# Rounding the feed-forward product to its high part: VectorE or ScalarE

### What does this kernel compute?

```python
def _layer(x, wqkv, qs, ksc, wo, lg, lb, w1, b1, w2, b2):
    ...
    q, k = rotary_xpos(l2norm(q) * qs, l2norm(k) * ksc)
    x = x + local_attention(q, k, v) @ wo
    h = shift_token(x)
    h = layernorm(h) * lg + lb
    h = h @ w1 + b1                      # 256 -> 2 x 682
    a, g = jnp.split(h, 2, axis=-1)
    h = a * jax.nn.gelu(g, approximate=False)
    x = x + h @ w2 + b2
```

### What was edited?

The high part of the product is no longer made by VectorE's `tensor_copy` behind its own product, but by an activation with `Copy` on ScalarE, which waits for the product. ScalarE gets the step `("f", "up")`, which the shared list has already: for the first two tiles it lies between the exponentials of the first window of scores, for the other four beside the steps `("a", "pv")` and `("a", "tt")`.

```diff
@@ scalar engine
+                def f_up(it, m):
+                    act.wait_ge(hid_done.sem, hid_done.at(it, m + 1))
+                    act.activation(hidT[0][:, m, :], hid[:, m % 2, :], ACT.Copy).then_inc(hid_hi.sem, 1)
+
...
-                                ("a", "pt"): prob_chunk, ("f", "hn"): f_hn, ("f", "ft"): f_ft, ("f", "gate"): lambda it, m: f_gate(it, m, layer),
+                                ("a", "pt"): prob_chunk, ("f", "hn"): f_hn, ("f", "ft"): f_ft, ("f", "gate"): lambda it, m: f_gate(it, m, layer), ("f", "up"): f_up,
@@ vector engine
                     dve.scalar_tensor_tensor(out=hid[:, m % 2, :], in0=bank[:, m % 2, :], scalar=b1[:, layer, m:m + 1], in1=gelu[:, m % 2, :],
                                              op0=ALU.add, op1=ALU.mult).then_inc(hid_done.sem, 1)
-                    dve.wait_ge(hid_done.sem, hid_done.at(it, m + 1))
-                    dve.tensor_copy(hidT[0][:, m, :], hid[:, m % 2, :]).then_inc(hid_hi.sem, 1)
```

### Where does the old version spend its time?

How to read it: one execution, slowest core, us unless ns; L and a number is a source line. 1 busy time by engine, 2 the same in 40 slices (tenths; PEclk the granted TensorE clock), 3 DMA queues, 4 the chain that set the end, 5 groups by cost and what they waited for, 6 DMA issues and landing times.

```text
span 1312.2 us, 19023 instructions
## 1 busy us (share of the span) xinstructions
PE 1091.4 (83%) x6614; PEld 784.9 (60%) x6618; DVE 836.4 (64%) x2160; ACT 627.4 (48%) x1353; POOL 457.3 (35%) x355
## 2 busy tenths in 40 slices
PE   5558889898888788887879889898898898898967
PEld 4436445444453343566668677686686686686756
DVE  4636786777776757436756658569538659558533
ACT  3212455455445346634643744645635635637521
POOL 3320320220121310313733735527515527528412
PEclk8867799889997898787889999899898999999979
DMA  4022113123115120021000000200110100100000
GB/s 124 13 59 47 26 45 50 41 62 61 25 45 120 17 56 33 1 81 41 32 1 16 33 1 16 81 19 15 46 65 16 49 1 16 48 16 33 1 33 16
DMA packets 25959, 49.38 MB, mean 38 GB/s; under 512 B 6289, under 2 KB 17041, under 8 KB 25873
## 3 DMA queue, kind: packets, MB, share of 16 engines
q1 hardware_dynamic: 18960, 39.88, 11.8%
q10 hardware_dynamic: 6912, 8.39, 1.9%
HBM read 27.02 MB, written 8.39 MB: 27 GB/s over the span
## 4 chain that ended last, share of the span: by engine, by line
PE 55%; DVE 16%; ACT 12%; POOL 7%; issue 5%; SPq 1%; DMA 1%; POOLq 0%; ACTq 0%; DVEq 0%
PE bank L1561 10%; PE bank L1562 9%; PE bank L1563 9%; PE bank L1810 5%; PE bank L1575 5%; PE bank L1732 4%; PE bank L1699 4%; DVE nmax L1309 3%; PE bank L1800 3%; POOL rnorm L825 2%; PE bank L1792 2%; ACT prob L1044 2%; SPq L621 1%; PE bank L1652 1%; ACT L1044 1%
## 5 line engine op out<-in xcount | busy, mean ns | idle before, releaser
L992 ACT ACTIVATE p<-bank 128x512 f32<-128x512 f32 x256 | 146.1, 594 | 106.4 <-PE bank L1719 104.5
L1309 DVE TENSOR_REDUCE nmax<-bank 128x1 f32<-128x512 f32 x256 | 167.9, 682 | 42.9 <-PE bank L1699 42.2
L843 POOL TENSOR_TENSOR prob<-prob,erec 128x512 f32<-128x512 f32 (+1 forms) x128 | 120.8, 946 | 156.6 <-DVE erec L1429 154.5
L825 POOL TENSOR_TENSOR rnorm<-sumsq_f,half_neg 128x16 f32<-128x16 f32 x32 | 92.9, 2902 | 230.4 <-DVE sumsq_f L1381 230.4
L1699 PE MATMUL bank<-kstack,qstack 48*128 48x512 f32 x256 | 122.5, 525 | 54.4 <-DVE nmax L1309 38.7
L1699 PEld LDWEIGHTS bank<-kstack,qstack 48*128 48x128 f32 x256 | 47.4, 201 | 142.2 <-DVE nmax L1309 92.7
L1719 PE MATMUL bank<-qstack,kstack 50*128 50x512 f32 x256 | 123.9, 525 | 0.6 <-ACT p L992 0.6
L761 POOL TENSOR_TENSOR vareps<-meanvar,ln_eps 128x4 f32<-128x4 f32 x16 | 3.2, 200 | 286.4 <-DVE meanvar L1148 286.3
L1800 PE MATMUL bank<-identx,prob 128*128 128x128 f32 x448 | 67.8, 290 | 36.4 <-ACT probT L2028 21.6
L1561 PE MATMUL bank<-wqkv_hi,hT_hi 128*128 128x512 f32 x192 | 82.2, 428 | 12.2 <-DVE hT_lo L1139 6.9
L1561 PE MATMUL bank<-fT_hi,w_hi 128*128 128x512 f32 x192 | 86.4, 450 | 5.1 <-DVE gelu L1515 3.4
(11 more groups left out here) (261 smaller groups left out, 2907.8 us busy)
## 6 DMA issues: line engine op xcount, KB each, us to landing
kstack<-kpT_hi SPq DMA_DIRECT2D x64, 64.0 KB, 2.3
qstack<-qpT_hi SPq DMA_DIRECT2D x64, 64.0 KB, 2.3
y_in<-stream SPq DMA_DIRECT2D x8, 512.0 KB, 4.5
r<-stream SPq DMA_DIRECT2D x8, 512.0 KB, 3.2
wqkv_raw<-in_wqkv SPq DMA_DIRECT2D x2, 1536.0 KB, 8.1
w_raw<-in_w SPq DMA_DIRECT2D x2, 1536.0 KB, 6.3
xb<-in_x ACTq DMA_DIRECT2D x4, 512.0 KB, 4.1
cb<-in_ctx ACTq DMA_DIRECT2D x4, 512.0 KB, 5.1
```

The lines of the kernel that those rows point to most:

```text
L825: pool.tensor_tensor(rnorm[:], sumsq_f[:], half_neg[:], ALU.pow).then_inc(rnorm_done.sem, 1)
L843: pool.tensor_tensor(prob[:, c, :, lo:], prob[:, c, :, lo:], erec[:, n, :].unsqueeze(2).to_broadcast([P, 2, 2 * P - lo]), ALU.mult).then_i ...
L992: act.activation(p1[:, n % XRING, (k % XG) * SEQ:(k % XG + 1) * SEQ], bank[:, 5 + k % 2, :], ACT.Exp).then_inc(p1_done.sem, 1)
L1309: dve.tensor_reduce(nmax1[:, qt, col:col + 1], bank[:, 3 + i % 2, :], X_AXIS, ALU.max, negate=True).then_inc(nmax1_done.sem, 1)
```

### What were the times without the change?

| | before |
|---|---|
| median of three runs | 1319.89 us (1307.41 to 1322.6) |
| the profiled execution's own time | 1313.99 us |
| its span | 1312.2 us |
| TensorE matmul busy | 1091.4 us (83%) |
| VectorE busy | 836.4 us (64%) |
| ScalarE busy | 627.4 us (48%) |
| GpSimd busy | 457.3 us (35%) |
| the chain that ended last | TensorE 55%, VectorE 16%, ScalarE 12%, GpSimd 7%, issue 5% |
| high parts `hidT_hi` on VectorE | 48, median 428 ns, longest 2684 ns |
| low parts `hidT_lo` on GpSimd | 48, median 1283 ns |

### What was predicted before the run?

The prediction took GpSimd's queue to pace the first windows and TensorE the later ones. From 1319.9 us it took off 3.5 us for GpSimd's pace, rounded to 1316 us, with a range of 1300 to 1326.

### Did it help?

The kernel now needs 0.59% less time.

The changed kernel takes 1311.72 us (median of 20 runs, 1296.23 to 1323.13), the kernel before 1319.16 us (median of 20, 1307.41 to 1327.38). The ratio is 0.9941 with a 95% interval of 0.9914 to 0.9968: a small gain of 4 to 11 us, clear of the noise.

A forecast was written before the change was run, and what follows sets the result against it.

The forecast's parts named there:

- GpSimd's pace: Interleaved batches: GpSimd runs faster once VectorE's casts no longer run beside its addition; about 3.5 us gained.
- the 3.5 us that the sum had: Seven interleaved batches: the gain taken, about 3.5 us, out of 4.9 us if the casts cost GpSimd the whole 0.70 us.
- the slowed addition: First window: GpSimd's addition r took 2.60 us beside both casts, against 1.90 us for qk of the same size.
- a wait that it had ruled out: First window: VectorE was said not to set the pace, so an earlier or 0.2 us later high part moves nothing.
- that discount: Seven interleaved batches: the step from 4.9 us to about 3.5 us of gain, given without a reason.
- VectorE does not set the pace there: First window: GpSimd's own queue delays the low part to 737.12, and ScalarE's next gelu waits for it until 738.43.
- the later windows would neither gain nor lose: Later windows: TensorE is the chain and the tightest copy just fits, so nothing was added.
- The copy of qT for the last window: Last tile: ScalarE's qT copy would end near 768.3, before the scores needing it start at 768.55; nothing added.
- under 1 us for the slower copies: Last feed-forward, running alone: slower copy lengthens the low part's path about 0.2 us for each of three tile pairs.
- The feared loss: All 48 ScalarE copies of 0.6 us on the chain: 28.8 us more, 1349 us; slower by over 2% given 0.06.

### Why the prediction came out as it did

**The main cause.** The change gains because VectorE's cast of the product, SBUF to SBUF, no longer collides with GpSimd's elementwise instructions in the first window of each of the seven interleaved batches. From the start of GpSimd's residual addition to the third gelu, which waits for GpSimd's first low part, those batches took 44.7 us before and 39.2 us after. With the unread cast put back on VectorE beside ScalarE's copy it was 46.0 us, and the part of the program in which the change acts, its second half, took 694.3 us, as before (694.9) and not 688.6 as in the changed kernel. With VectorE making the high part from PSUM by a longer instruction it was 39.3 us; with 14 more casts it was 58.3 us, and the kernel slower (ratio to before 1.0067, 1.0031 to 1.0103).

**That the gain is GpSimd's pace and that the kernel would be slightly faster: right.** The forecast was 1316 us from 1319.9, a ratio of 0.997; measured were 1311.72 against 1319.16 us, 0.9941 (0.9914 to 0.9968). The time lies in the range of 1300 to 1326 us, but the gain is about twice the 3.5 us that the sum had. That it came no further off is in part luck: of the 5.5 us, only 2.0 came by the slowed addition that the sum counted, and 3.5 by a wait that it had ruled out.

**The size of the slowed addition: too large.** The forecast took the 0.70 us by which the addition was longer than another GpSimd instruction of the same size, times seven, and of these 4.9 us about 3.5, with no row for that discount. Without the casts the addition takes 2.41 instead of 2.64 us, so 0.23 us was the casts' and the rest is the instruction's own length; a further 0.18 us was in the short product behind it. Together that is 0.40 us in each of five batches, 2.0 us.

**That VectorE does not set the pace there: wrong in two batches of seven.** The prediction held that GpSimd's low part, behind GpSimd's own queue, holds the next gelu, whatever VectorE does. It was read from one batch, in which the cast began 0.07 us ahead of the addition and slowed it. In two others the addition began at or just ahead of the cast's start, and the cast, 0.43 us when alone, took 2.66 and 2.68 us. VectorE's next maxima and ScalarE's exponentials behind them came late, and these, not GpSimd's low part, held the gelu: 1.73 us in each. The longest cast of 2684 ns stood among the numbers before, and was not followed to the exponentials behind it. Five times 0.40 and twice 1.73 is 5.5 us.

**What else lies in the second half's 6.3 us.** They are a net. Besides the 5.5 us, the time from the fifth batch's start to its addition was 3.0 us shorter after the change (18.5 instead of 21.5 us); in the 10 us ahead of that batch TensorE's granted clock was 1.00, and 0.50 before. The last feed-forward gave 1.8 us back, and the windows behind the third gelu 0.4. None of this is needed for the gain: with only the first two tiles on ScalarE the clock ahead of the fifth batch was 0.50 and the last feed-forward 42.7 us, both as before, and the second half was still 5.7 us shorter, 5.4 of them from the addition to the third gelu.

**That the later windows would neither gain nor lose: right within what shows.** From the third gelu to the next batch the seven batches took 474.2 us in all, against 473.8 before, and 472.9 with only the last four tiles on ScalarE. The copy of qT for the last window did stand behind ScalarE's new copy: after, it ran from 775.56 to 776.14 us in the second interleaved batch, and the scores that need it began at 776.37. It just fitted.

**The last feed-forward, under 1 us for the slower copies (named, but not added): the wrong cost.** The copies cost nothing that shows: with the unread cast put back, where the last feed-forward is that of the changed kernel, and with only the first two or only the last four tiles on ScalarE, the last low part ended 28.25 to 28.30 us after this stretch began, and 28.29 us before the change. In the changed kernel's own trace it was 28.58 us, but there the first product, ahead of any copy, was already 0.32 us later. Yet the stretch took 44.5 instead of 42.7 us, at a granted clock of 0.81 instead of 0.86. In it the changed kernel has a stretch of 3.4 us, some 29 us from its start, in which TensorE's clock fell to half, 1.2 GHz, and the kernel before has none there. A fall of the same length stood there, too, in both other kernels in which ScalarE made the later tiles' high parts (44.2 us each) and in the one in which VectorE made them from PSUM (45.7 us), and none in the two others in which VectorE cast them (42.7 us each). Why the clock falls in the one and not in the other was not tried.

**The feared loss, all 48 copies on the chain at 0.6 us: did not come.** In the first window ScalarE had idle time for its copies: after the change it still waits 1.16 us for GpSimd's low part.

The time alone would not have settled this. The first half of the program, which has nothing of the change, took 617.3 to 629.1 us in the seven traces, with its granted clock between 0.81 and 0.85; that is more than the whole effect. With the first two tiles alone on ScalarE the ratio was 0.9983 (0.9947 to 1.0018), though its second half (689.2 us) has the whole gain, and with the last four alone it was 1.0045 (1.0008 to 1.0082), which its second half does not explain; that stays open.

### What carries over to other kernels?

When the same instruction of VectorE takes 0.43 us in one place and 2.68 in another, look at what GpSimd runs at that time before looking for a semaphore: a stretched duration is a wait that no idle column shows. A cheap copy between SBUF tiles can cost itself the rest of GpSimd's instruction (2.25 us here), or that instruction a few tenths. Moving it to ScalarE, or reading PSUM instead, took that away here, though both replacements are longer; what they cost elsewhere has to be read as well, as the product from PSUM lost 3.0 us in the last feed-forward. And read every batch of a repeated stretch, not one: which of two engines came first was settled by less than 0.1 us and differed from batch to batch.

### What did the runs show of the hardware?

A 128x512 cast from SBUF to SBUF that started while GpSimd ran an elementwise instruction took its own 0.43 us or lasted until 0.27 to 0.29 us after that instruction's end, whichever was later: 2.68 us beside an addition of 2.41, 0.80 us behind the rest of a low part, 2.63 us for the second of two casts in a row. A cast that started first took its 0.43 us, and GpSimd's addition of 2.41 us then took 2.64. Casts are not alone in this: VectorE's comparison of the 128x16 sums `sumsq_f` with a floor, from SBUF to SBUF, took 0.16 or 0.17 us alone and up to 1.84 us beside GpSimd's multiplication `qk`, before and after the change alike. VectorE's products, which read PSUM and one SBUF tile, kept 0.73 to 0.75 us beside the same addition.

The Trainium skill, GPSIMD Engine Reference, section "8. Key points", states that GpSimd shares its SBUF interfaces with VectorE and contends with VectorE instructions in a 2-port performance mode or with two SBUF inputs. The casts agree, with the numbers above. For two SBUF inputs the traces show no cost, in one pairing only: VectorE's sum of the rotated halves took 1.22 to 1.23 us in all 28 places where it starts while GpSimd's `rnorm` runs, an instruction on only 16 elements per partition. Beside a larger GpSimd instruction no run here shows it.

The Trainium skill, VectorE: DVE Perf Modes, section "The perf-mode tier table", states that an fp32 copy within SBUF runs at twice the rate, and, under "Why PSUM operands drop a tier", that an fp32 one with a PSUM operand does not. The direction agrees: 0.43 us for the cast against 0.68 us for VectorE's copy of kT from PSUM, both of 128x512, a factor of 1.6 over whole instructions.
